# One layer with attention and a mixture of experts: gate and shared-adapter products merged, second product of the expert adapter stacked in 98 contraction rows

**Profiler page.** The page is one execution under the profiler, slowest core; times in us unless marked ns, Lnnn a source line. Parts: engine busy times, 40 slices in busy tenths (PEclk is TensorE's granted clock), DMA queues, the critical chain, the costliest instruction groups (busy, mean ns, idle before and its releaser), DMA issues.

```text
span 1275.7 us, 16247 instructions
## 1 busy us (share of the span) xinstructions
PE 1228.1 (96%) x5872; PEld 852.5 (67%) x5872; DVE 896.2 (70%) x874; ACT 754.0 (59%) x849; POOL 0.2 (0%) x4
## 2 busy tenths in 40 slices
PE   5997999979999999999999999999999999999998
PEld 3446577768666766776667667666766776677665
DVE  4213344475798598869886987788598869877983
ACT  1100333334878477667766784777577667857781
POOL 0000000000000000000000000000000000000000
PEclk9997999988999999999999999999999999999998
DMA  7506000152799789969988998899699969988980
GB/s 267 219 1 264 0 1 1 33 179 71 267 363 364 267 302 365 356 231 341 365 291 287 355 365 282 287 357 365 223 349 361 343 237 349 361 288 295 356 298 33
DMA packets 140667, 329.70 MB, mean 258 GB/s; under 512 B 15458, under 2 KB 34229, under 8 KB 139870
## 3 DMA queue, kind: packets, MB, share of 16 engines
q1 hardware_dynamic: 140638, 329.30, 72.2%
HBM read 328.24 MB, written 1.05 MB: 258 GB/s over the span
## 4 chain that ended last, share of the span: by engine, by line
PE 95%; DVE 2%; ACT 1%; issue 1%; DMA 1%; SPq 0%; ACTq 0%; DVEq 0%
PE ps L1148 19%; PE ps L1141 18%; PE ps L1152 9%; PE ps L1143 9%; PE ps L1158 7%; PE ps L1173 7%; PE ps L1074 3%; PE ps L968 2%; PE ps L939 2%; PE ps L1111 1%; PE ps L1181 1%; PE ps L1046 1%; PE ps L1196 1%; PE ps L1014 1%; PE ps L1031 1%; PE ps L1033 1%
## 5 line engine op out<-in xcount | busy, mean ns | idle before, releaser
L769 DVE TENSOR_TENSOR w_lo<-raw,w_hi 128x2048 fp32r<-128x2048 f32 x288 | 654.5, 2289 | 170.8 <-ACT w_hi L493 170.4
L493 ACT ACTIVATE w_hi<-raw 128x2048 fp32r<-128x2048 f32 x288 | 551.6, 1919 | 145.0 <-PE ps L1173 58.3
L1141 PE MATMUL ps<-w_hi,xs_hi 128*80 128x512 f32 x512 | 202.1, 395 | 1.3 <-DVE w_lo L769 1.3
L1141 PE MATMUL ps<-w_hi,xs_lo 128*80 128x512 f32 x512 | 200.4, 391 | 0.0
L1148 PE MATMUL ps<-w_hi,hid_hi 128*80 128x512 f32 x512 | 162.6, 399 | 0.0
L1148 PE MATMUL ps<-w_hi,hid_lo 128*80 128x512 f32 x512 | 159.8, 393 | 0.0
L1152 PE MATMUL ps<-w_lo,hid_hi 128*80 128x512 f32 x512 | 138.8, 393 | 0.0
L1143 PE MATMUL ps<-w_lo,xs_hi 128*80 128x512 f32 x512 | 138.3, 391 | 0.0
L1141 PEld LDWEIGHTS ps<-w_hi,xs_hi 128*80 128x80 f32 x512 | 75.6, 148 | 45.6 <-DVE w_lo L769 2.1
L1148 PEld LDWEIGHTS ps<-w_hi,hid_lo 128*80 128x80 f32 x512 | 75.6, 148 | 42.6
L1152 PEld LDWEIGHTS ps<-w_lo,hid_hi 128*80 128x80 f32 x512 | 75.7, 148 | 42.5
(11 more groups left out here) (228 smaller groups left out, 1232.3 us busy)
## 6 DMA issues: line engine op xcount, KB each, us to landing
raw<-in_L_ffn_w_dram SPq DMA_DIRECT2D x256, 1024.0 KB, 5.5
raw<-in_L_ffn_sw_dram SPq DMA_DIRECT2D x32, 1024.0 KB, 7.1
ring<-in_L_attn_Wout_dram SPq DMA_DIRECT2D x4, 2048.0 KB, 15.2
ring<-in_ctx_dram SPq DMA_DIRECT2D x2, 2048.0 KB, 9.1
ring<-in_L_attn_Wkvb_dram SPq DMA_DIRECT2D x1, 4096.0 KB, 24.7
ring<-in_L_attn_Wqb_dram SPq DMA_DIRECT2D x1, 3072.0 KB, 17.4
arena<-in_L_attn_Wkva_dram SPq DMA_DIRECT2D x1, 1280.0 KB, 16.1
x_sb<-in_x_dram SPq DMA_DIRECT2D x1, 1024.0 KB, 6.1
```

Of the source, the lines that this page charges most:

```text
L493: nc.scalar.activation(w_s[0][:, n % SPLIT, :], raw[:, n % RAW, :], ACT.Copy).then_inc(w_hi_done, 1)
L769: nc.vector.tensor_tensor(w_s[1][:, n % SPLIT, :], raw[:, n % RAW, :], w_s[0][:, n % SPLIT, :].bitcast(F32), ALU.subtract).then_inc(w_lo_d ...
L1141: mm(to, xs_s[part][:, 4 * x + c, :], hi[:, c, :], start=(x == 0 and c == 0 and part == 0), stop=False)
```

**Old kernel.**

- time, median of 3: 1279.02 us (1274.5 to 1279.6)
- the profiled execution: 1277.9 us, span 1275.7 us, mean granted clock of TensorE 0.979
- PE busy (matmul): 1228.1 us, 96%
- PEld busy (weight load): 852.5 us, 67%
- DVE busy (VectorE): 896.2 us, 70%
- ACT busy (ScalarE): 754.0 us, 59%
- chain that ended last: PE 95%, DVE 2%, ACT 1%, issue 1%, DMA 1%
- DMA: 329.70 MB, mean 258 GB/s

**Task.**

```python
logits = xt @ gate_w                                   # 1024 x 8
probs_full = softmax(logits); top_p, top_i = top_k(probs_full, 2)
for k in range(2):
    buf = rows of xt that choice k sends to expert e, cap = 40 of them
    h = gelu(einsum('ecd,edf->ecf', buf, w1) + b1)     # 1024 -> 4096
    y = einsum('ecf,efd->ecd', h, w2) + b2             # 4096 -> 1024
    a = einsum('ecr,erd->ecd', gelu(einsum('ecd,edr->ecr', buf, wd)), wu)   # rank 32
    out = out + w[:, None] * (y + a)[token's row]
sh = gelu(xt @ sw1 + sb1) @ sw2 + sb2
sh = sh + gelu(xt @ swd) @ swu
out = out + 0.2 * sh
```

**Modification.**

- Gate and shared adapter: their weights now lie side by side in one tile, 64 columns wide (8 of the gate, 24 of zeros, 32 of swd), which is loaded after the attention's output has been added and the tile has been zeroed. One product per 128 channels has these as stationary and the 256 tokens as moving operand; before, the gate had the tokens as stationary operand and 8 columns moving. The logits come out turned (8 x 256), so ScalarE copies them out and TensorE turns them back.
- Second adapter product: the activations are stacked in 98 rows as high, low, high and two rows of ones; the weights as high, high, low, with the bias's low and high part. The product is made in fp32r. ScalarE copies the high parts (n = 10 and 12), VectorE subtracts the low parts (n = 10 and 12), and the DMA loads the expert's wu three times and its bias twice, at n = 20 of the expert before instead of behind its last product.
- Memory: sel shares its tile with y, and combT becomes bfloat16, to make room.

```diff
+        y_all = sb("y_all", [P, 4 * HALF], F32R)
+        y_s = [y_all[0:SLOTS, 2 * p * HALF:2 * (p + 1) * HALF].rearrange("s (a b) -> s a b", a=2) for p in range(2)]
+        sel = y_all[:, 0:NT * E * SLOTS].rearrange("p (t n) -> p t n", t=NT)
...
+        wub_st = sb("wub_st", [3 * AR + 2, 2, HALF], F32R)
+        ga_st = sb("ga_st", [3 * AR + 2, SLOTS], F32R)
-        combT = late_part(2048, [E, TOK], rows=SLOTS)
+        combT = late[0:SLOTS, 2048:3072].bitcast(BF16).rearrange("s (e t) -> s e t", e=E)
         wd_sb = late_part(4096, [NC, AR])
-        wub_sb = late_part(4352, [2, HALF], rows=AR + 1)
-        swub_sb = late_part(5376, [2, HALF], rows=AR + 1)
-        ga = late_part(6400, [SLOTS], rows=AR + 1)
-        gs = late_part(6480, [TOK], rows=AR + 1)
+        wub_raw = late_part(3072, [2, HALF], rows=3 * AR + 2)
+        swub_sb = late_part(4352, [2, HALF], rows=AR + 1)
+        ga = late_part(5376, [SLOTS], rows=AR)
+        gs = late_part(5456, [TOK], rows=AR + 1)
+        gate_swd = late_part(5712, [NC, 2 * AR])
+        logT = late_part(6224, [TOK], rows=E)
...
             sp.wait_ge(x2_ready, NT * 2)
-            sp.dma_start(wd_sb, swd.rearrange("(c p) r -> p c r", p=P)).then_inc(wd_in, 16)
-            sp.dma_start(wub_sb[0:AR].rearrange("p a b -> p (a b)"), wu[0]).then_inc(wub_in, 16)
-            sp.dma_start(wub_sb[AR:AR + 1].rearrange("p a b -> p (a b)"), b2[0:1, :]).then_inc(wub_in, 16)
+            sp.wait_ge(gate_zeroed, 1)
+            sp.dma_start(gate_swd[:, :, 0:E], gate_w.rearrange("(c p) e -> p c e", p=P)).then_inc(gate_in, 16)
+            sp.dma_start(gate_swd[:, :, AR:2 * AR], swd.rearrange("(c p) r -> p c r", p=P)).then_inc(gate_in, 16)
+            sp.dma_start(wd_sb, wd[0].rearrange("(c p) r -> p c r", p=P)).then_inc(wd_in, 16)
             sp.dma_start(swub_sb[0:AR].rearrange("p a b -> p (a b)"), swu).then_inc(swub_in, 16)
             sp.dma_start(swub_sb[AR:AR + 1].rearrange("p a b -> p (a b)"), sb2.rearrange("(a d) -> a d", a=1))\
                 .then_inc(swub_in, 16)
-            sp.wait_ge(adapt_ps, 1)
-            sp.dma_start(wd_sb, wd[0].rearrange("(c p) r -> p c r", p=P)).then_inc(wd_in, 16)
+
+            sp.wait_ge(gate_ps, 1)
+            sp.wait_ge(norm_lo, NT)
+            for g in range(3):
+                sp.dma_start(wub_raw[g * AR:(g + 1) * AR].rearrange("p a b -> p (a b)"), wu[0]).then_inc(wub_in, 16)
+            for g in range(2):
+                sp.dma_start(wub_raw[3 * AR + g:3 * AR + g + 1].rearrange("p a b -> p (a b)"), b2[0:1, :]).then_inc(wub_in, 16)
 
             def load(e, n, source_e, m):
                 sp.wait_ge(w_lo_done, NHALF * e + n + 1)
@@ -381,13 +393,16 @@
                     else:
                         load(e, n, e + 1, n + RAW - NHALF)
                     if n == 10:
-                        sp.wait_ge(adapt_ps, e + 2)
+                        sp.wait_ge(adapt_ps, e + 1)
                         sp.dma_start(wd_sb, wd[bass.ds(e + 1, 1)].rearrange("a (c p) r -> p (a c) r", p=P)).then_inc(wd_in, 16)
-                sp.wait_ge(y_ps, e + 2)
-                sp.dma_start(wub_sb[0:AR].rearrange("p a b -> p (a b)"),
-                             wu[bass.ds(e + 1, 1)].rearrange("a r d -> (a r) d")).then_inc(wub_in, 16)
-                sp.dma_start(wub_sb[AR:AR + 1].rearrange("p a b -> p (a b)"), b2[bass.ds(e + 1, 1), :])\
-                    .then_inc(wub_in, 16)
+                    if n == 20:
+                        sp.wait_ge(wub_stacked, e + 1)
+                        for g in range(3):
+                            sp.dma_start(wub_raw[g * AR:(g + 1) * AR].rearrange("p a b -> p (a b)"),
+                                         wu[bass.ds(e + 1, 1)].rearrange("a r d -> (a r) d")).then_inc(wub_in, 16)
+                        for g in range(2):
+                            sp.dma_start(wub_raw[3 * AR + g:3 * AR + g + 1].rearrange("p a b -> p (a b)"),
+                                         b2[bass.ds(e + 1, 1), :]).then_inc(wub_in, 16)
...
                 if n == 4:
-                    act.wait_ge(adapt_ps, e + 2)
-                    nc.scalar.activation(ga[0:AR, :], ps[0:AR, 7, 0:SLOTS], ACT.Gelu).then_inc(ga_ready, 1)
+                    act.wait_ge(adapt_ps, e + 1)
+                    nc.scalar.activation(ga, ps[0:AR, 7, 0:SLOTS], ACT.Gelu).then_inc(ga_ready, 1)
+                if n == 10:
+                    act.wait_ge(ga_ready, e + 1)
+                    nc.scalar.activation(ga_st[0:AR, :], ga, ACT.Copy).then_inc(ga_hi_done, 1)
+                    nc.scalar.activation(ga_st[2 * AR:3 * AR, :], ga, ACT.Copy).then_inc(ga_hi_done, 1)
+                if n == 12:
+                    act.wait_ge(wub_in, 80 * e + 80)
+                    nc.scalar.activation(wub_st[:, :, :], wub_raw, ACT.Copy).then_inc(wub_hi_done, 1)
...
             half(0, 0)
+            act.wait_ge(gate_ps, 1)
+            nc.scalar.activation(logT, ps[0:E, 4, 0:TOK], ACT.Copy).then_inc(logT_ready, 1)
             half(0, 1)
             act.wait_ge(g_neg_ready, 1)
             for t in range(NT):
-                nc.scalar.activation(g_exp[:, t, :], ps[:, 4, t * E:(t + 1) * E], ACT.Exp, bias=g_neg[:, t:t + 1],
+                nc.scalar.activation(g_exp[:, t, :], ps[:, 7, t * E:(t + 1) * E], ACT.Exp, bias=g_neg[:, t:t + 1],
                                      accum_out=g_sum[:, t:t + 1]).then_inc(g_exp_ready, 1)
-            act.wait_ge(adapt_ps, 1)
-            nc.scalar.activation(gs[0:AR, :], ps[0:AR, 7, 0:TOK], ACT.Gelu).then_inc(gs_ready, 1)
+            nc.scalar.activation(gs[0:AR, :], ps[AR:2 * AR, 4, 0:TOK], ACT.Gelu).then_inc(gs_ready, 1)
...
+                if n == 10:
+                    dve.wait_ge(ga_hi_done, 2 * e + 2)
+                    nc.vector.tensor_tensor(ga_st[AR:2 * AR, :], ga, ga_st[0:AR, :].bitcast(F32), ALU.subtract)\
+                        .then_inc(ga_stacked, 1)
+                if n == 12:
+                    dve.wait_ge(wub_hi_done, e + 1)
+                    low = slice(2 * AR, 3 * AR + 1)
+                    nc.vector.tensor_tensor(wub_st[low, :, :], wub_raw[low], wub_st[low, :, :].bitcast(F32), ALU.subtract)\
+                        .then_inc(wub_stacked, 1)
...
+            nc.vector.memset(gate_swd, 0.0).then_inc(gate_zeroed, 1)
             layernorm(2, fN)
-            nc.vector.memset(ga[AR:AR + 1, :], 1.0)
+            nc.vector.memset(ga_st[3 * AR:3 * AR + 2, :].bitcast(F32), 1.0)
             nc.vector.memset(gs[AR:AR + 1, :], 1.0)
             nc.vector.memset(ct_e[:, :].bitcast(F32), 0.0)
-            for y in y_s:
-                nc.vector.memset(y[:, :, :].bitcast(F32), 0.0)
+            nc.vector.memset(y_all[:, NT * E * SLOTS:4 * HALF].bitcast(F32), 0.0)
...
-            dve.wait_ge(gate_ps, 1)
-            link(nc.vector.tensor_reduce(g_max[:, :], ps[:, 4, 0:NT * E].rearrange("p (t e) -> p t e", t=NT), X, ALU.max))
+            dve.wait_ge(log_ps, 1)
+            link(nc.vector.tensor_reduce(g_max[:, :], ps[:, 7, 0:NT * E].rearrange("p (t e) -> p t e", t=NT), X, ALU.max))
             nc.vector.tensor_scalar(g_neg[:, :], g_max[:, :], -1.0, None, ALU.mult).then_inc(g_neg_ready, 1)
...
@@ -1115,7 +1147,7 @@
             def adapter(e):
 
                 pe.wait_ge(combT_ready, 4)
-                pe.wait_ge(wd_in, 16 * e + 32)
+                pe.wait_ge(wd_in, 16 * e + 16)
                 for c in range(NC):
...
                 if n == FIRST_HALF["w2", STEPS - 1] + 1:
-                    pe.wait_ge(wub_in, 32 * e + 32)
+                    pe.wait_ge(ga_stacked, e + 1)
+                    pe.wait_ge(wub_stacked, e + 1)
                     for a in range(2):
-                        last = mm(ps[0:SLOTS, 3 + a, :], ga, wub_sb[:, a, :], start=False, stop=True)
+                        last = mm(ps[0:SLOTS, 3 + a, :], ga_st[:, :], wub_st[:, a, :], start=False, stop=True)
                     last.then_inc(y_ps, 1)
 
 
             layernorm_turn(2, fN)
-            pe.wait_ge(gate_in, 16)
-            for t in range(NT):
-                for c in range(NC):
-                    last = mm(ps[:, 4, t * E:(t + 1) * E], fT[:, c, t * P:(t + 1) * P], gate_sb[:, c, :],
-                              start=(c == 0), stop=(c == NC - 1))
+            pe.wait_ge(gate_in, 32)
+            for c in range(NC):
+                last = mm(ps[0:2 * AR, 4, 0:TOK], gate_swd[:, c, :], fT[:, c, :], start=(c == 0), stop=(c == NC - 1))
             last.then_inc(gate_ps, 1)
-
-            pe.wait_ge(wd_in, 16)
-            for c in range(NC):
-                last = mm(ps[0:AR, 7, 0:TOK], wd_sb[:, c, :], fT[:, c, :], start=(c == 0), stop=(c == NC - 1))
-            last.then_inc(adapt_ps, 1)
-
+            pe.wait_ge(logT_ready, 1)
+            for t in range(NT):
+                last = turn(ps[:, 7, t * E:(t + 1) * E], logT[:, t * P:(t + 1) * P], ident[0:E, 0:E])
+            last.then_inc(log_ps, 1)
 
             pe.wait_ge(norm_lo, NT)
             half(0, 0)
```

(39 more changed lines are left out.)

**Predicted.** The prediction took TensorE to bound the kernel in both places, busy 96% of the span. It summed 4.5 us (gate stage) + 10.8 us (second adapter products) - 1 us (split) = 14.3 us off 1279.0 us: 1265 us, range 1258 to 1273.

**Effect.** Faster: a run takes 1.1% less time than it did.

The changed kernel took 1264.76 us, median of 4 runs (1262.61 to 1266.34), against 1279.31 us for the kernel before beside it: ratio 0.989, 95% interval 0.9874 to 0.9906. It is faster by 1.1%. The runs of the kernel before fall into two groups, 1273.5 to 1274.6 us and 1277.3 to 1280.2 us, and three of its four here lay in the upper one.

The account below looks back on a forecast made before the run.

Parts of the forecast that it names:

- Gate stage: Ahead of the experts: the first shared tile starts 4.9 us earlier, of which 4.5 us count after the later routing.
- merged product 5.13 us: Gate stage: the merged product takes as long as the shared adapter's, 5.13 us, with a turn of about 0.3 us behind it.
- the shared tile waits for its low part: End of the gate stage: merged product through by 290 us, the first shared tile then held until 291.52 us.
- the routing's delay: Behind the gate stage: the logits' detour over ScalarE delays routing by about 1 us, most of it hidden behind the shared tile.
- The weights' late load: Gate stage: the merged product is through by 290 us if its late-loaded weights have landed by 284 us.
- The product's saving: Each expert's second adapter product: 0.5 us instead of 1.87 us, saving 1.35 us per expert, 10.8 us in all.
- What is given back: Experts: the stacked weights' split makes the next low part about 0.1 us late; 1 us charged over eight experts.
- The small subtraction: VectorE in each expert: the smaller of the two added subtractions for the stacked weights' split costs 0.15 us.
- The large one: VectorE in each expert: the larger added subtraction costs about half of a 2.29 us weight subtraction, 1.15 us.
- strongest way to no change: Split delays weight tiles 1.3 us per expert, 10.4 us, late gate weights eat the rest: 1278 us; chance of same 0.12.

**Why the prediction was right in the total, and which terms missed.**

The forecast was 1265 us, the measurement 1264.76 us. It was right in the total in part by luck, as its errors cancel. The main cause of the outcome is that TensorE, which bounds the kernel, lost two pieces of slow float32 work: the expert adapter's second product went from 1.87 us to 0.46 us in each of eight experts, and the shared tile behind the gate stage starts 4.0 to 4.2 us earlier. An expert's period fell from 118.49 to 117.55 us, 7.5 us in all; of the 4.2 us 3.4 us are left behind the routing.

- **What bounds the kernel.** The prediction took TensorE as the bound in both places. Right for the kernel before: between 430 and 1120 us of it TensorE waited for no other engine. With the gate part undone and the stack kept, the kernel took 1270.0 us where the changed one took 1265.3 us; with the stack undone and the gate part kept, an expert's period went back to 118.52 us. The two parts add up within the noise.
- **Gate stage.** Forecast: merged product 5.13 us, the shared tile waits for its low part, 4.9 us given back, 4.5 us after the routing's delay. The wait for the low part was foreseen and came: the stage went from 23.80 to 19.56 us, 4.24 us. The 5.13 us were no fixed price: they were read where the granted clock was 0.70, and the merged product took 5.79 us at 0.62 and 3.64 us at 1.00, with the same stage time, since the low part ends it. The weights' late load cost nothing, but the zeroing of their tile, a VectorE instruction of 0.48 us ahead of the layer norm, was counted nowhere. In all five profiles with the zeroing the turn of the layer norm's output starts 7.36 us after the attention's last product, in all three without it 6.89 us, and the low part is ready 19.41 us after it instead of 18.94 us. Those 0.47 us, and 0.15 us from the low part to the tile's first product, are nearly all that is missing from the 4.9 us. The routing's delay was taken as 0.4 us: from the first shared tile to the first gathering product passed 8.76 us instead of 7.97 us, at the full clock both times, so 0.8 us. By the trace it is not the detour itself, as VectorE takes the logits up as soon as it is through with the shared tile's low part. It is that VectorE is making the next half tile's low part when TensorE has the ranks ready; no run tried another order. So 3.4 us are left of the 4.5 us.
- **The product's saving.** Forecast 1.35 us per expert, for two products that take 0.5 us instead of 1.87 us. With VectorE's wait out of the way (the weights split at n = 3) the period was 116.89 us, 1.60 us under the kernel before: 12.8 us over eight experts instead of 10.8 us. The product itself accounts for 1.41 us; the rest lies at its two ends: it starts 0.93 us behind the start of the four products ahead of it instead of 1.03 us, and the next tile's first product takes 0.12 us instead of 0.22 us. What makes these two was not tried. That the type is the cause was shown directly: the same stack of 98 rows in plain float32 put the period at 118.76 us, 1.21 us over the changed kernel's. The Trainium skill, "FP8 and Floating Point Precision", section TensorE Precision Notes, says that true FP32 takes four passes through the array; the trace is close to that, with 1.87 us before and 1.67 us for the same stack against 0.46 us, factors of 4.1 and 3.6. The Trainium skill, "TensorE: Matmul & The Clock Gate", section "Step-by-step: what each phase is for", has a product's throughput go by its moving columns alone; the trace agrees, as 98 rows and 128 rows both went by at 0.23 us for 512 columns.
- **What is given back: the term that missed.** The prediction charged 0.1 us of wait per expert, 1 us in all. Moving only the split of the stacked weights away from the half tile n = 12 to n = 3 gained 0.66 us per expert, 5.3 us in all: five times the charge. The reading was right in kind (VectorE has 0.47 us to spare there, the tile n = 13 comes late) and wrong in size. The small subtraction of 32 x 80 at n = 10 was priced at 0.15 us; two weight tiles with it between them start 2.58 us apart (462.12 and 464.70 us) and two without it 2.2 us, so it costs 0.38 us, and VectorE has no idle time between it and n = 12 in which to absorb it. The large one took 1.22 us instead of 1.15 us, and 0.06 us of gaps. That makes 0.38 + 1.22 + 0.06 - 0.47 = 1.19 us of delay against 477.51 - 476.8 = 0.7 us of margin, 0.5 us late. The trace has the tile's first product 1.03 us behind the start of the combining product instead of 0.45 us, 0.58 us late, and taking 0.06 us longer, which together is 0.64 of the 0.66 us. The 0.1 us of the forecast was a difference of two numbers near 0.7 us, so each small error in a price came through whole. The largest error was the small subtraction's, 0.23 of 0.36 us.
- **The total.** By the stages the change gives 4.2 - 0.8 + 7.5 = 10.9 us, against 14.3 us forecast. The measured 14.1 us (by the ratio 0.989, interval 12.0 to 16.1 us) has some 3 us more. In the two profiled executions 2.3 us of it lie ahead of the change, in the attention stage, whose granted clock was 0.77 before and 0.83 after between 90 and 120 us. That is not the change's doing: in another execution of the changed kernel the clock there was 0.77 too, and its attention ended at 274.5 us, later than in the kernel before (272.6 us). Besides, the kernel before ran at 1273.5 to 1274.6 us or at 1277.3 to 1280.2 us, and three of the four runs that the forecast is held against were of the slower kind. So the total fell on the forecast by misses that cancel: the given-back time was 4.3 us larger and the gate stage gave 1.1 us less than counted, while the product's saving was 2.0 us more and chance in the runs added some 3 us. What makes the kernel before take one or the other time was not tried and stays open.
- **The risk named.** The prediction's strongest way to no change was that the split delays weight tiles by 1.3 us per expert and that late gate weights eat the rest. The first happened at half of that size, 0.66 us; the second did not happen.

**What to carry to other kernels.**

Where TensorE bounds a stage, a short product in plain float32 costs like one four times as long; stacking the high and low parts along the contraction makes it one pass, and costs TensorE nothing more as long as rows are left. The price is paid by the engines that make the parts, so put that work where their idle time is longer than it: the same subtraction cost 0.66 us at n = 12 and nothing at n = 3, where VectorE idled for 5 us. The same goes for small side work of the change, as the 0.48 us of zeroing a tile ahead of the layer norm. A delay that is the small difference of an added time and a margin is to be summed from measured starts, with every small instruction at its full distance from start to start, and given a range of its own.

**What the runs showed of the hardware that was not expected.**

A VectorE subtraction of 33 x 1024 took 1.22 us, as long as one of 128 x 1024 in the same kernel (1.22 us): fewer partitions made it no shorter.

The gathering products, whose code is the same in all kernels, took 11.0 us in four of the eight profiles and 9.5 us in the other four. These are stretches of the kernel before and of the changed one (busy time of each engine, granted clock, DMA share, GB/s):

```profile
304.00:315.00 11.00, 10.65 (x62) 10.65 (x63) 4.38 (x12) 3.06 (x7) 0.00 (x0) 0.84 0.04 15
```

```profile
298.00:308.00 10.00, 9.42 (x64) 9.42 (x65) 4.61 (x12) 3.06 (x7) 0.00 (x0) 1.00 0.32 106
```

At a mean granted clock of 0.84, between the two levels of 1.2 and 2.4 GHz, they took 11.03 us, at 1.00 they took 9.49 us. All three profiles with the two separate products have the 11.0 us, and four of the five with the merged one the 9.5 us. In those five a low stretch lay in the merged product itself (0.62 in the changed kernel's first profile), in the first shared tile (0.65 from 294.1 to 302.5 us, in its second one) or in the product and the gathering (0.54 and 0.84, with the split at n = 3). A stage's gain or loss of 1.5 us in one pair of profiles can be this alone, which is why the parts were judged by stages that read the same in every profile with the same code.
